# PNA column loop: 1 KB gathered rows holding g and its negative, one 256-wide maximum per column

**Profiler page.** The page is one execution under the profiler, slowest core; times in us unless marked ns, Lnnn a source line. Parts: engine busy times, 40 slices in busy tenths (PEclk is TensorE's granted clock), DMA queues, the critical chain, the costliest instruction groups (busy, mean ns, idle before and its releaser), DMA issues. The chain is left out here.

```text
span 3654.7 us, 49138 instructions
## 1 busy us (share of the span) xinstructions
PE 2354.4 (64%) x11868; PEld 1332.6 (36%) x11915; DVE 2190.4 (60%) x6896; ACT 665.8 (18%) x1474; POOL 1289.6 (35%) x1342
## 2 busy tenths in 40 slices
PE   5999889987979965445456654444547644544463
PEld 2444345744646632222224322222224322222232
DVE  6998776473354555555556655555557555555566
ACT  0245622520131120000001400000003200000012
POOL 3000000002000056566652456565650555555630
PEclk8999989998989987677678777676778776766786
DMA  3123366264435445445441344444430544444421
GB/s 117 54 108 137 133 235 228 90 220 159 160 122 175 160 162 170 153 155 169 143 150 49 102 165 157 139 163 135 168 125 5 174 157 135 166 138 147 154 77 36
DMA packets 151740, 510.85 MB, mean 140 GB/s; under 512 B 32178, under 2 KB 51280, under 8 KB 150720
## 3 DMA queue, kind: packets, MB, share of 16 engines
q1 hardware_dynamic: 94254, 348.65, 27.2%
q0 software_dynamic: 43536, 93.43, 9.2%
q10 hardware_dynamic: 13826, 67.12, 4.6%
HBM read 278.95 MB, written 230.13 MB: 139 GB/s over the span
## 5 line engine op out<-in xcount | busy, mean ns | idle before, releaser
L685 POOL DMA_INDIRECT rows_g<-a_dram,idx_now x1173 | 1137.2, 970 | 1251.1 <-DMA a_dram<-g 482.4
L1834 PE MATMUL psum<-hs,slab 128*128 128x384 bf16 x6600 | 1207.2, 343 | 140.8 <-issue 91.2
L1834 PEld LDWEIGHTS psum<-hs,slab 128*128 128x128 bf16 x6600 | 676.9, 103 | 687.6 <-issue 310.4
L1235 DVE SCALAR_TENSOR_TENSOR run<-run,mask_pt,rows_g 128x128 f32<-128x128 f32 x1170 | 404.2, 345 | 296.1 <-issue 254.2
L1238 DVE SCALAR_TENSOR_TENSOR run<-run,mask_pt,rows_g 128x128 f32<-128x128 f32 x1170 | 402.5, 344 | 43.6 <-issue 30.3
L2025 PE MATMUL psum<-identity,std_now 128*128 128x128 f32 x75 | 31.1, 415 | 529.9 <-ACT std_now L1658 471.4
L1771 PE MATMUL psum<-onehot_key,onehot_lane 128*128 128x512 bf16 (+1 forms) x1921 | 351.5, 337 | 26.2 <-issue 21.0
L2032 PE MATMUL psum<-w_U,vturned 128*128 128x384 f32 x150 | 116.1, 875 | 321.2 <-ACT vturned L1666 320.8
L801 DVE TENSOR_SCALAR onehot_key<-key_row,key_at 128x1600 bf16<-128x1600 f16 x492 | 309.7, 629 | 0.0
L1658 ACT ACTIVATE std_now<-var_now,eps 128x128 f32<-128x128 f32 x75 | 30.1, 401 | 1398.7 <-DVE var_now L1197 815.5
L1771 PEld LDWEIGHTS psum<-onehot_key,onehot_lane 128*128 128x128 bf16 x1968 | 158.3, 99 | 204.5 <-issue 31.4
(11 more groups left out here) (342 smaller groups left out, 2825.1 us busy)
## 6 DMA issues: line engine op xcount, KB each, us to landing
slab<-at_part SPq DMA_DIRECT2D x200, 800.0 KB
scan_dram<-run SPq DMA_DIRECT2D x291, 512.0 KB
at_part<-part_now ACTq DMA_DIRECT2D x50, 800.0 KB, 4.0
sums_dram<-run ACTq DMA_DIRECT2D x43, 576.0 KB, 3.3
rows_g<-a_dram,idx_now POOLq DMA_INDIRECT x1173
rows_g<-in_attr SPq DMA_DIRECT2D x43, 148.5 KB
a_dram<-g SPq DMA_DIRECT2D x15, 320.0 KB, 2.8
agg<-sel_dram SPq DMA_DIRECT2D x3, 1600.0 KB
```

The lines of the kernel that those rows point to most:

```text
L685: nc.gpsimd.indirect_dma_start(rows_g[:, slot, j, :], None, a_dram, bass.IndirectOffsetOnAxis(ap=idx_now[:, slot, j:j + 1], axis=0)).then_ ...
L1235: V.scalar_tensor_tensor(at[:, 0:D], before[:, 0:D], mark, rows, ALU.add, ALU.max).then_inc(s_run, 1)
L1834: T_.matmul(ps[:, 0:3 * D], counts[:, k * P:(k + 1) * P], hs[:, k, at:at + 3, :].rearrange("p s f -> p (s f)"), start=(k == 0), stop=False ...
```

**Old kernel.**

| what | value |
|---|---|
| timed runs, median | 3129.13 us |
| span of the profiled execution | 3654.7 us |
| busy VectorE / GpSimd / TensorE / ScalarE | 2190.4 / 1289.6 / 2354.4 / 665.8 us |
| granted TensorE clock over the span | 0.804 |
| gathers of the three steps, first starts | 1292.7 us to 3489.7 us |
| DMA share in 1300 to 1900 us | 0.48 |
| ScalarE copy of g out of PSUM, 128x640 (L1626) | 0.67 us |
| store of a fifth of g to `a_dram`, issue to landing | 2.8 us |
| VectorE TENSOR_TENSOR 128x128 (L1205) | 0.29 us |

**Reference program.**

```python
msg = concatenate([h[src], h[dst]], axis=-1) @ Mw.T + Mb
s1 = segment_sum(msg, dst);  s2 = segment_sum(msg * msg, dst)
mx = segment_max(msg, dst);  mn = segment_min(msg, dst)
mean = s1 / degc
var = relu(s2 / degc - mean * mean);  std = sqrt(var + STD_EPS)
agg = concatenate([mx, mn, std, var], axis=-1)
h_neigh = concatenate([agg, agg * (logd / DELTA), agg * (DELTA / logd)], axis=-1)
u = concatenate([h, h_neigh], axis=-1) @ Uw.T + Ub
# then batch norm, the mix product, leaky relu, the residual, layer norm, elu
```

**Modification.**

`a_dram` has rows of 256 numbers: g, and -g, which ScalarE or VectorE makes after each fifth of g (in `edge_sum`, free at that point) and a second store writes. A gathered row is 1 KB. A column's two instructions of 128 numbers, a maximum and a minimum, become one maximum over 256 numbers, whose second half is the negated minimum; each now reads the output of the instruction just before it. The final merge takes the sign back. ScalarE takes `edge_sum` for its next use only when all ten stores have landed, and `hidden` shares memory with the now larger `rows_g`.

```diff
@@ -127,7 +127,7 @@
 def gnn_kernel(nc, ins, out):
     at_part = [nc.dram_tensor(f"at_part{i}", [NB, P, NB * P], BF16, kind="Internal").ap() for i in range(2)]
-    a_dram = nc.dram_tensor("a_dram", [NP, D], F32, kind="Internal").ap()
+    a_dram = nc.dram_tensor("a_dram", [NP, 2 * D], F32, kind="Internal").ap()
     x3_dram = nc.dram_tensor("x3_dram", [P, NB, D], F32, kind="Internal").ap()
     scan_dram = nc.dram_tensor("scan_dram", [EP + 1, 2 * D], F32, kind="Internal").ap()
     sel_dram = nc.dram_tensor("sel_dram", [P, NP], F32, kind="Internal").ap()
...
@@ -257,11 +257,10 @@
         g = sb("g", [P, NB, D], F32)
         ft = sb("ft", [P, NP], F32)
         ft2 = sb("ft2", [P, NP], F32)
-        turned = sb("turned", [P, 2, 4 * D], F32)
-        hidden = sb("hidden", [P, 2, HC, P], F32)
+        turned = sb("turned", [P, 2, 2 * D], F32)
         idx_now = sb("idx_now", [P, RING, Q], I32)
-        rows_g = sb("rows_g", [P, RING, Q, D], F32)
+        rows_g = sb("rows_g", [P, RING, Q, 2 * D], F32)
         run = sb("run", [P, RING, Q, 2 * D], F32)
         var_tmp = sb("var_tmp", [P, 4, D], F32)
         var_now = sb("var_now", [P, D], F32)
...
@@ -272,10 +271,11 @@
             "p (b s f) -> p b s f", b=NB, s=2)
         own_max = hs[:].rearrange("p b s f -> p (b s f)").bitcast(F32)[:, NB * 2 * D:NB * 3 * D].rearrange(
             "p (b f) -> p b f", b=NB)
-        own_min = ft[:].rearrange("p (b f) -> p b f", b=NB)
+        own_neg = ft[:].rearrange("p (b f) -> p b f", b=NB)
         rows_flat = rows_g[:].rearrange("p r q f -> p (r q f)")
         attr = rows_flat[0:ET * AE, 0:3 * ET * P].rearrange("p (s q e) -> p s q e", s=3, q=ET)
         we3 = rows_flat[0:ET * AE, 3 * ET * P:4 * ET * P]
+        hidden = rows_flat[:, 4 * ET * P:4 * ET * P + 2 * HC * P].rearrange("p (s k e) -> p s k e", s=2, k=HC)
         esum = run[:].rearrange("p r q f -> p (r q f)")[:, 0:3 * EC * D].rearrange("p (s j f) -> p s j f", s=3, j=EC)
         same = var_tmp[:].rearrange("p k f -> p (k f)")[:, 0:T]
         row_hi, row_mid, row_lo = [var_tmp[:, 0:2, :].rearrange("p k f -> p (k f)")[:, i * D // 2:(i + 1) * D // 2]
...
@@ -551,9 +551,10 @@
             sp.dma_start(x3_dram, x[:]).then_inc(s_x3, 16)
             for l in range(LAYERS):
                 for i in range(NG):
-                    sp.wait_ge(s_g[i], l + 1)
-                    sp.dma_start(a_dram[GB * i * P:(GB * i + GB) * P, :].rearrange("(b p) f -> p b f", p=P),
-                                 g[:, GB * i:GB * i + GB, :]).then_inc(s_a_out, 16)
+                    for half, source in enumerate((g, edge_sum)):
+                        sp.wait_ge(s_g[i], 2 * l + 1 + half)
+                        sp.dma_start(a_dram[GB * i * P:(GB * i + GB) * P, half * D:half * D + D].rearrange(
+                            "(b p) f -> p b f", p=P), source[:, GB * i:GB * i + GB, :]).then_inc(s_a_out, 16)
                 if l == 0:
                     sp.wait_ge(s_x3, 16)
                     sp.wait_ge(s_sel_out, 16)
...
@@ -569,7 +570,7 @@
                 def write_runs(first, k):
                     i, n = first + k, len(cols_of(k)) if isinstance(first, int) and first == 0 else Q
                     sp.wait_ge(s_prime, 1)
-                    sp.wait_ge(s_run, 2 * T * l + 2 * Q * i + 2 * n)
+                    sp.wait_ge(s_run, T * l + Q * i + n)
                     sp.dma_start(scan_dram[0:EP, :].rearrange("(p t) f -> p t f", p=P)[:, ds(Q * i, n), :],
                                  run[:, k % RING, 0:n, :]).then_inc(s_st[k % RING], 16)
...
@@ -675,7 +676,7 @@
                     bass.IndirectOffsetOnAxis(ap=end_idx[:, b:b + 1], axis=0)).then_inc(s_eends, 16)
             for l in range(LAYERS):
-                pool.wait_ge(s_a_out, 16 * NG * l + 16 * NG)
+                pool.wait_ge(s_a_out, 32 * NG * l + 32 * NG)
                 def gather(first, k):
                     slot, n = k % RING, len(cols_of(k)) if isinstance(first, int) and first == 0 else Q
                     pool.wait_ge(s_const, N_CONST)
...
@@ -1134,11 +1134,14 @@
                 dve.wait_ge(s_gm, NG * l + i + 1)
                 at = 2048 + 1024 * (i % 2)
                 V.tensor_copy(flat(g)[:, GB * D * i:GB * D * (i + 1)], psum[:, at:at + GB * D]).then_inc(s_g[i], 1)
+                dve.wait_ge(s_g[i], 2 * l + 1)
+                V.tensor_scalar(flat(edge_sum)[:, GB * D * i:GB * D * (i + 1)], flat(g)[:, GB * D * i:GB * D * (i + 1)],
+                                -1.0, None, ALU.mult).then_inc(s_g[i], 1)
             def first_indices(l):
                 if l:
-                    dve.wait_ge(s_run, 2 * T * l)
+                    dve.wait_ge(s_run, T * l)
                 for k in range(RING):
                     V.tensor_copy(idx_now[:, k, :], src_pt[:, Q * k:Q * k + Q]).then_inc(s_idx, 1)
...
@@ -1225,20 +1228,14 @@
                     for j in range(n):
                         at, rows = run[:, slot, j, :], rows_g[:, slot, j, :]
                         if whole and k == 0 and j == 0:
-                            V.tensor_copy(at[:, 0:D], rows).then_inc(s_run, 1)
-                            V.tensor_copy(at[:, D:2 * D], rows).then_inc(s_run, 1)
+                            V.tensor_copy(at, rows).then_inc(s_run, 1)
                             continue
                         before = run[:, slot, j - 1, :] if j else run[:, (slot - 1) % RING, Q - 1, :]
-                        mark = mask_pt[:, ds(Q * i + j, 1)]
-                        steps = 2 * Q * i + (2 * T * l + 2 * j)
-                        dve.wait_ge(s_run, steps - 1)
-                        V.scalar_tensor_tensor(at[:, 0:D], before[:, 0:D], mark, rows, ALU.add,
+                        dve.wait_ge(s_run, Q * i + (T * l + j))
+                        V.scalar_tensor_tensor(at, before, mask_pt[:, ds(Q * i + j, 1)], rows, ALU.add,
                                                ALU.max).then_inc(s_run, 1)
-                        dve.wait_ge(s_run, steps)
-                        V.scalar_tensor_tensor(at[:, D:2 * D], before[:, D:2 * D], mark, rows,
-                                               ALU.subtract, ALU.min).then_inc(s_run, 1)
                     if not whole or k + RING < GT:
-                        dve.wait_ge(s_run, 2 * Q * i + (2 * T * l + 2 * n))
+                        dve.wait_ge(s_run, Q * i + (T * l + n))
                         if whole:
                             take_indices(0, k + RING)
                         else:
...
@@ -1264,9 +1261,9 @@
                 both_sums(NB - 1, (NB - 1) % 2)
                 dve.wait_ge(s_last_turned, l + 1)
-                for e, (first_op, then_op) in enumerate(((ALU.add, ALU.max), (ALU.add, ALU.min))):
-                    last = V.tensor_tensor_scan(carry_t[:, e, 1:P + 1], mask_turn[:, e, :], bank(0)[:, e * P:(e + 1) * P],
-                                                carry_t[:, e, 0:1], first_op, then_op)
+                for e in range(2):
+                    last = V.tensor_tensor_scan(carry_t[:, e, 1:P + 1], mask_turn[:], bank(0)[:, e * P:(e + 1) * P],
+                                                carry_t[:, e, 0:1], ALU.add, ALU.max)
                 last.then_inc(s_carry_t, 1)
                 take_part(NB - 2)
                 variances(NB - 1)
...
@@ -1279,12 +1276,12 @@
                         dve.wait_ge(s_ends[i], 16 * GB * l + 16 * GB)
                         V.tensor_tensor(ends[:, at, 0, :], ends[:, at, 0, :], own_max[:, at, :], ALU.max)
                     elif part == 1:
-                        step(V.tensor_tensor(ends[:, at, 1, :], ends[:, at, 1, :], own_min[:, at, :], ALU.min))
+                        step(V.tensor_tensor(ends[:, at, 1, :], ends[:, at, 1, :], own_neg[:, at, :], ALU.max))
+                    elif part == 2:
+                        V.tensor_tensor(ends[:, at, 0, :], ends[:, at, 0, :], edge_sum[:, at, :], ALU.add)
                     else:
-                        ins_ = V.tensor_tensor(ends[:, at, part - 2, :], ends[:, at, part - 2, :],
-                                               edge_sum[:, at, :], ALU.add)
-                        if part == 3:
-                            ins_.then_inc(s_merged, 1)
+                        V.tensor_tensor(ends[:, at, 1, :], edge_sum[:, at, :], ends[:, at, 1, :],
+                                        ALU.subtract).then_inc(s_merged, 1)
                 dve.wait_ge(s_vu, NB * l + NB)
                 for i in range(PAIRS):
...
@@ -1292,7 +1289,8 @@
                     ps = bank(2 + i % 4).rearrange("p (b s f) -> p b s f", b=2, s=2)[:, 0:at.stop - at.start]
                     dve.wait_ge(s_carry_mm, PAIRS * l + i + 1)
                     V.tensor_tensor(own_max[:, at, :], ps[:, :, 0, :], g[:, at, :], ALU.max)
-                    V.tensor_tensor(own_min[:, at, :], ps[:, :, 1, :], g[:, at, :], ALU.min).then_inc(s_own, 1)
+                    V.scalar_tensor_tensor(own_neg[:, at, :], g[:, at, :], -1.0, ps[:, :, 1, :], ALU.mult,
```

(24 more changed lines are left out.)

**Effect.** The edit hardly moved the run time (+0.31%).

The kernel became slower by 0.3%: 3135.82 us median (3132.01 to 3137.94) against 3128.63 us (3124.92 to 3130.56), seven runs each, ratio 1.0031 with a 95% interval of 1.0021 to 1.0040. That is 7.2 us.

The account below looks back on a forecast made before the run. The prediction took GpSimd's gathers as the bound of the column loop, so VectorE's changes would not reach the end; the step heads added 8 us to 3129 us, giving 3137 us, range 3070 to 3180.

Parts of the forecast that it names:

- the head of each PNA step: Start of each step: last negative, its store and ScalarE's held-back takes of edge_sum add 2 to 4 us, 8 us in all.
- GpSimd's 1498 us: Column loops of three steps: gathers of 1137 us plus issue between them of 361 us, taken as the bound.
- VectorE's lateness in the profiled execution: Column loop: 408 us of GpSimd waiting for indices, taken mostly as a cost of being profiled, absent in timed runs.
- The gaps of 0.3 us between gathers: GpSimd in the column loop: 0.34 us of issue between two gathers, 361 us over three steps, counted as real.
- The wide maximum: VectorE, per column: 0.58 us against 0.527, 62 us more over 1173 columns if VectorE were the bound.
- The ring of 16 columns: Gathered rows in the column loop: their bytes double, and the ring should cover the longer landing; no time added.
- The way to the faster side: VectorE's dispatch in the column loop bounds timed runs too; half of 254 us returns, less 62 us: about 3065 us; faster 0.30.
- VectorE's 254 us of issue gaps: VectorE's idle time named issue before the column maximum in the first profile, taken mostly as a cost of being profiled.

**Why the prediction was right.**

The prediction gave 3137 us, slower, in a range of 3070 to 3180 us; measured were 3135.82 us against 3128.63 us. The main cause of the 7.2 us is the head of each PNA step, where the negative of g is made, stored and waited for. With that head alone, gathers and column instructions as before, the kernel was already slower by a ratio of 1.0035 (1.0021 to 1.0049) against the change's 1.0031. The mechanism was forecast; how close the number came is in part luck, as the terms below show.

- **GpSimd sets the pace of the column loop.** The prediction took GpSimd's 1498 us for the gathers of three steps as the bound and called VectorE's lateness in the profiled execution a cost of being profiled. A second profile of the kernel before spans 3128.6 us in place of 3654.7, GpSimd waits 36 us for indices in place of 408, and the loops of the three steps take 1494.7 us, after the change 1493.4 us. So the lateness belonged to that one execution and not to profiling; what stretched it stays open. With a quarter of the gathers left out the kernel took 2811.4 us against 3122.4. The clue had been the page's span beside the timed runs: 526 us of idle time that the timed executions did not have.
- **The gaps of 0.3 us between gathers are no artefact.** The prediction counted them in, rightly, but with the 361 us of the stretched trace; the second profile has 320.6. That its 1498 us came so near the measured 1494.7 is luck: 40 us too much of issue stand in the place of the 36 us of waiting for indices that it left out. Which idle times of a stretched trace are real cannot be told from their name.
- **The wide maximum saves VectorE nothing.** Forecast were 0.58 us a column against 0.527 for a maximum and a minimum; measured 0.63. Both terms were a little low: the 256-wide instruction takes 0.486 us, where 0.345 + 0.12 = 0.465 was reckoned, and the step to the next one that depends on it adds about 0.15 us, where 0.11 was reckoned. Maximum and minimum alternated, so that each started 0.263 us after the other, while that one (0.345 us) was still running; one maximum per column has nothing to fill that time with. VectorE's busy time fell from 2168.4 to 2102.9 us, and its time per column rose. With a quarter of the gathers left out, so that VectorE counted, the wide form took 2869.9 us and the narrow one 2811.4; 44 us of that lie in the loops, 11 in the heads. The Trainium skill, page "VectorE: DVE Perf Modes", section "Rules for kernel authors", says of chained VectorE operations not to fuse them for performance, and to keep down their count rather than the semaphores. These two runs agree with the first half and go against the second: half the count was slower, because it came at the price of a dependence.
- **Twice the bytes per gather cost no time that the runs resolve.** The mean gather took 968 ns after and 973 before, and the DMA share in 1900 to 2300 us rose from 0.61 to 0.75 without a longer loop. The ring of 16 columns covered the landing, as forecast. The closest pair of runs has the head and two instructions per column in both: 3136.70 us with rows of 512 B and 3141.57 us with 1 KB, the intervals of their ratios overlapping.
- **The head: 2 to 4 us a step.** Measured 2.8, 3.8 and 3.9 us, from the first store of g to the first gather: inside the forecast in each step, but 10.5 us together against the forecast 8. The two profiled executions differ by 5.7 us only, as other stretches came 4.8 us shorter, 2.2 of them ahead of the first store of g, a point that two traces of the same code up to there reach 2.7 us apart. The parts are those named, the negative, its store and the waits for it: ten stores in place of five in SyncE's queue, the last ones 1.1 us apart, GpSimd's first gather behind the last of them, ScalarE idle for 4.51 us before it may overwrite `edge_sum`, TensorE idle for 4.80 us behind it. One part was not foreseen: the prediction took the landing of a store at the 2.8 us of before, and with twice the stores the median was 3.6 us for g and 4.3 us for the negative. How much ScalarE's and TensorE's waits add beside the late gather was not separated.
- **The way to the faster side** rested on half of VectorE's 254 us of issue gaps coming back. In the second profile of the kernel before, VectorE's wait ahead of the maximum is for gathered rows, 335.8 of 381.8 us; the gaps of 254 us were not there to be saved.

**What to carry to other kernels.**

Compare a profile's span with the timed runs first: where it is longer by a sixth, sum the busy times and the fixed pitch of each engine, and profile again before believing who waits for whom. When two short instructions on independent halves become one wide one in a recurrence, reckon the distance between dependent starts, not busy time: two alternating chains hide each other's latency. A change off the path is not free if it needs a preparation on it; here the doubled stores at the head of each step were all that the runs resolve.

**What the runs showed of the hardware.**

VectorE's work slows GpSimd's gathers. One 128-wide VectorE operation more per column (335 us in all, with two inputs from SBUF) lengthened the mean indirect gather from 973 to 1007 ns, 40 us over 1173 gathers, with no more waiting of GpSimd for anything; the kernel took 42 us longer. Within the trace of the kernel before, gathers with no VectorE work beside them took 942 ns, those beside VectorE instructions with two tensor inputs 1003 ns, and 21 that had one-input VectorE work beside them 941 ns. The Trainium skill, "GPSIMD Engine Reference", section "Specifications", says that GpSimd's SBUF interfaces are shared with VectorE, with contention from its instructions that have two SBUF inputs: the traces agree, and the added operation puts the price at 0.12 us per us of VectorE work (40 / 335).

The time of a gather on GpSimd does not depend on the bytes of a row here: 128 rows took 973 ns at 512 B and 968 ns at 1 KB.

With twice the stores in one queue each lands later. With ten stores of 320 KB at the head of a step in place of five, the median from issue to landing was 3.6 us for g and 4.3 us for its negative, in place of 2.8 us; with the negative in a tensor of its own it was 3.5 and 4.2 us.
